# W1 as the stationary operand, so that g leaves PSUM transposed; mean and Dn rows spread from SBUF; four homes for y

### Which function is being tuned?

```python
h = relu(layernorm(x))                                  # layer 1
agg = (adj @ h) / maximum(adj.sum(-1), 1e-6)
x = x + relu(concat([h, agg]) @ W.T)

h = relu(layernorm(x))                                  # layer 2, hidden width 512
H = (adj != 0); Dn = 1 / (H @ adj[0]); Be = 1 / H.sum(axis=0)
conv(v, W, b) = Dn * (H @ (Be * (H.T @ (v @ W.T)))) + b
g = relu(conv(h, W1, b1))
y = conv(layernorm(g) * gamma + beta, W2, b2)
x = x + (y + h)
```

### What was edited?

hidden keeps blocks of W1 stationary and streams uT, so that PSUM holds g with the hidden units on partitions; the transposes of g are gone. Dn can then no longer be applied as one scalar for each partition: it multiplies uT in PSUM, from a row spread over all partitions by two DMAs. b1 is a scalar of each partition in ScalarE's relu. The variance of g comes from squares about a shift: GpSimd adds the squares of the four hidden blocks, two narrow matmuls sum them over partitions, and two more columns of W2_hi give the mean. The row of means is kept in SBUF instead of DRAM. A is formed for graph b+2 instead of b+1, QV is done in two parts, adjT and y have four buffers instead of two, and the fill holds what step(g0) did.

```diff
 def hidden(g):
-    for c in range(NC):
-        product(ps_w1(g)[c], three(
-            lambda f: uT_hi[:, f, part(c)], lambda f: uT_lo[:, f, part(c)],
-            lambda f: W1_hi[:, f, :], lambda f: W1_lo[:, f, :])).then_inc(w1out_ready, 1)
+    for h in range(2):
+        if h == 1 and g.plus(-1).exists and not late(g):
+            pe.wait_ge(qf_ready, g.plus(-1).count(NC))
+        for j in range(2):
+            o = 2 * h + j
+            i = product(ps_g(g)[h][:, j, :], three(
+                lambda f: W1_hi[:, f, part(o)], lambda f: W1_lo[:, f, part(o)],
+                lambda f: uT_hi[:, f, :], lambda f: uT_lo[:, f, :]))
+        i.then_inc(w1out_ready, 1)
-def g_transposed(g_, c):
-    for o in range(HC):
-        i = pe.transpose(ps_gT[c][:, o, :], g[:, c, part(o)], ident[:, :])
-    i.then_inc(gT_ready, 1)
+def square_mean(g):
+    pe.wait_ge(square_sum_ready, g.count(1))
+    pe.wait_ge(shift_sq_ready, g.count(1))
+    for c in range(NC):
+        i = pe.matmul(ps_q[c][:, F + 2:F + 4], square_sum[:, part(c)], per_hidden[:, 0:2],
+                      start=True, stop=True)
+    i.then_inc(square_mean_ready, 1)
 def q_raw(g, c):
     if c == 0:
...
+    elif not late(g):
+        pe.wait_ge(squares_ready, g.count(NC))
+    q_half(g, c, 0)
+    q_half(g, c, 1)
 # TensorE, one step
 def step(b):
-    uT(b); R(first); A(first, 0); hidden(b); A(first, 1); y_out(done)
-    g_transposed(b, 0); g_transposed(b, 1); QV(ahead); q_raw(b, 0); q_raw(b, 1)
+    uT(b); square_mean(done); R(first); A(ahead); QV(ahead, 0); hidden(b)
+    y_out(done); QV(ahead, 1); q_raw(b, 0); q_raw(b, 1)
 # ScalarE
-def relu_g(g_, c):
-    act.activation(g[:, c, :], g[:, c, :], ACT.Relu, accum_out=gsum[:, c:c + 1])
-def squares_3(g_):
-    for c in range(NC):
-        i = act.activation(squares[:, c, :], g[:, c, :], ACT.Square, scale=HID ** -0.5,
-                           bias=nmean3[:, c:c + 1], accum_out=var3[:, c:c + 1])
+def relu_g(g, h):
+    act.wait_ge(w1out_ready, g.count(NC, h + 1))
+    for j in range(2):
+        i = act.activation(ps_g(g)[h][:, j, :], ps_g(g)[h][:, j, :], ACT.Relu,
+                           bias=b1_s[:, 2 * h + j:2 * h + j + 1])
+def squares_3(g, h):
+    act.wait_ge(gT_lo_ready, g.count(NC, h + 1))
+    act.activation(squares[:, 2 * h:2 * h + 2, :], ps_g(g)[h], ACT.Square, bias=neg_shift[:, 0:1])
+# ScalarE's step, behind the hidden product: relu_g(b, 0); gT_high(b, 0); relu_g(b, 1);
+# gT_high(b, 1); squares_3(b, 0); h_2(first); h2_high(first); squares_3(b, 1)
 # VectorE
-def conv1(g_, c):
-    dve.scalar_tensor_tensor(out=g[:, c, :], in0=ps_w1(g_)[c][:, :], scalar=Dn[g_.slot4][:, c:c + 1],
-                             in1=b1_bc[:, :], op0=ALU.mult, op1=ALU.add)
+def scale_uT(g):
+    dve.wait_ge(dn_spread[g.slot], g.dn_count())
+    dve.tensor_tensor(by_chunk(ps_uT(g)), by_chunk(ps_uT(g)),
+                      node_row(dn_bc[g.slot]).unsqueeze(1).to_broadcast([P, NC, NC, P]), ALU.mult)
+def var_3(g):
+    for c in range(NC):
+        i = dve.tensor_scalar(var3[:, c:c + 1], ps_q[c][:, F + 2:F + 3], shift_sq[:, c:c + 1], 0.0,
+                              ALU.subtract, ALU.max)
 # GpSimd
+def sum_squares(g):
+    pool.tensor_tensor(pair_sum[:, :, :], squares[:, 0:2, :], squares[:, 2:4, :], ALU.add)
+    pool.tensor_tensor(square_sum[:, :], pair_sum[:, 0, :], pair_sum[:, 1, :], ALU.add)
 # SyncE
+def store_dn(g):
+    sp.dma_start(dn_row_s[g.slot][:, :], Dn[g.slot4][:, :])
+def spread_dn(g):
+    sp.dma_start(dn_bc[g.slot][:, :], dn_row_s[g.slot][:, :].unsqueeze(1).to_broadcast([1, P, N]))
```

More of the change, by code:

```diff
@@ L339, in wab_low, with w2_centre @@
                                    ALU.subtract).then_inc(wab_ready, 1)
-            def w2_centre(o):
-                pool.tensor_tensor(W2c[:, o, :], W2g[:, o, :], w2_mean[:, :], ALU.subtract).then_inc(w2_centred, 1)
+            def w2_centre():
+                pool.wait_ge(w2_mean_ready, 1)
+                pool.wait_ge(w2g_ready, 1)
+                for o in range(HC):
+                    i = pool.tensor_tensor(W2c[:, o, :], W2g[:, o, :], w2_mean[:, :], ALU.subtract)
+                i.then_inc(w2_centred, 1)
             def w2_low():
@@ L410, in y_part @@
+                pool.tensor_tensor(y[g.slot4][:, :, :], x1b[:, :, :], h2[:, :, :],
                                    ALU.add).then_inc(ypart_ready, 1)
+            def sum_squares(g):
+                pool.wait_ge(squares_ready, g.count(NC))
+                pool.tensor_tensor(pair_sum[:, :, :], squares[:, 0:2, :], squares[:, 2:4, :],
+                                   ALU.add).then_inc(pair_sum_ready, 1)
+                pool.wait_ge(pair_sum_ready, g.count(1))
+                pool.tensor_tensor(square_sum[:, :], pair_sum[:, 0, :], pair_sum[:, 1, :],
+                                   ALU.add).then_inc(square_sum_ready, 1)
@@ L470, in drain @@
                 rstd_last(1)
-            run(pool, step, [fill, lambda: step(g0)], drain)
+            run(pool, step, [fill], drain)
         @block.scalar
@@ L585, in step @@
             def step(b):
-                done, first, ahead = b.plus(-1), b.plus(1), b.plus(2)
-                if b.exists:
-                    uT_high(b)
-                if first.exists and done.exists:
-                    B_low(first)
+                done, first, ahead, far = b.plus(-1), b.plus(1), b.plus(2), b.plus(3)
+                if done.exists:
+                    shift_squares(done)
+                if ahead.exists:
+                    hT_high(ahead)
+                    B_low(ahead)
+                uT_high(b)
+                if ahead.exists:
+                    A_high(ahead, 0)
+                    A_high(ahead, 1)
+                    adj_high(ahead)
                 if done.exists:
@@ L650, in fill @@
                 Q_copy(g1, 1)
+                A_high(g1, 0)
+                A_high(g1, 1)
                 cb_copy()
-                B_high(g1)
+                shift_copy()
+                w2_scale()
                 hT_high(g2)
+                uT_high(g0)
+                w2_high()
+                V_high(g2, 0)
+                Q_copy(g2, 0)
+                B_high(g2)
+                relu_g(g0, 0)
+                gT_high(g0, 0)
+                adj_high(g2)
+                relu_g(g0, 1)
+                gT_high(g0, 1)
+                squares_3(g0, 0)
+                h_2(g1)
+                squares_3(g0, 1)
+                h2_high(g1)
+                A_high(g2, 0)
+                A_high(g2, 1)
+                V_high(g2, 1)
+                Q_copy(g2, 1)
+                Be_high(g3)
+                B_high(g3)
             def drain():
+                shift_squares(z0)
                 uT_high(z1)
-                B_low(z2)
                 q_high(z0, 0)
@@ L673, in drain @@
                 relu_g(z2, 0)
+                gT_high(z2, 0)
                 relu_g(z2, 1)
-                gT_high(z2, 0)
                 gT_high(z2, 1)
+                squares_3(z2, 0)
+                squares_3(z2, 1)
+                shift_last(0)
+                shift_last(1)
                 q_high(z2, 0)
                 q_high(z2, 1)
-            run(act, step, [fill, lambda: step(g0)], drain)
+            run(act, step, [fill], drain)
         @block.vector
@@ L920, in fill @@
                 aggr_1(g2)
-                degrees(g0)
+                degree(g0, 0)
+                degree(g0, 1)
                 deg_rec(g0)
@@ L938, in fill @@
-                Be_high(g1)
+                aggr_1(g3)
                 V_low(g1, 0)
-                Be_low(g1)
+                A_low(g1, 0)
+                A_low(g1, 1)
                 V_low(g1, 1)
+                D_rec(g1)
                 centre_xT(g2)
-                B_low(g1)
+                D_n(g1)
+                scale_uT(g0)
+                H_T(g2)
+                hT_low(g2)
                 uT_low(g0)
-                degrees(g1)
+                degree(g1, 0)
+                degree(g1, 1)
@@ L971, in fill, with sum_squares_last @@
-                V_low(g2, 1)
-            def stats_3(c):
-                dve.wait_ge(g_ready, z2.count(NC, c + 1))
-                dve.bn_stats(stats3[:, c, :], g[:, c, :]).then_inc(stats3_ready, 1)
-            def aggr_3(c):
-                dve.bn_aggr(mv3[:, c, :], stats3[:, c, :]).then_inc(mv3_ready, 1)
+                V_low(g2, 1)
+                A_low(g2, 0)
+                A_low(g2, 1)
+                D_rec(g2)
+                D_n(g2)
+                centre_xT(g3)
+            def sum_squares_last(h):
+                dve.wait_ge(squares_ready, z2.count(NC, h + 1))
+                dve.tensor_tensor(pair_sum[:, h, :], squares[:, 2 * h, :], squares[:, 2 * h + 1, :],
+                                  ALU.add).then_inc(pair_last_ready, 1)
+                if h == 1:
+                    dve.wait_ge(pair_last_ready, 2)
+                    dve.tensor_tensor(square_sum[:, :], pair_sum[:, 0, :], pair_sum[:, 1, :],
```

(134 more changed lines are left out.)

622 lines of the change are left out of this document (328 added, 294 removed).

### What did one profiled run look like?

One profiled execution on the slowest core, in us unless ns is written; L12 is line 12 of the kernel. 1 busy time (PEld: TensorE's weight loads), 2 busy tenths in 40 slices (PEclk: granted clock), 3 DMA queues, 4 the chain that ended last, 5 costly groups with the idle time before them and its releaser, 6 DMA issues.

```text
span 494.3 us, 10978 instructions
## 1 busy us (share of the span) xinstructions
PE 481.2 (97%) x3264; PEld 443.6 (90%) x3264; DVE 426.1 (86%) x1326; ACT 382.0 (77%) x992; POOL 323.1 (65%) x506
## 2 busy tenths in 40 slices
PE   6989999999999999999999999999999999999986
PEld 5778999999999999999999999999999999999975
DVE  4787889888889988888988888898888899888875
ACT  2677787788878778888777887877888787788762
POOL 3685666676666677666667666666766667777533
PEclk9899999999999999999999999999999999999999
DMA  8342554535454445344354445534444536532001
GB/s 268 114 76 28 95 94 77 75 69 88 82 90 79 91 68 73 76 92 93 78 76 76 80 86 87 85 82 73 74 85 80 91 89 83 68 63 43 23 23 42
DMA packets 48725, 39.75 MB, mean 80 GB/s; under 512 B 10816, under 2 KB 48064, under 8 KB 48704
## 3 DMA queue, kind: packets, MB, share of 16 engines
q1 hardware_dynamic: 48704, 39.50, 43.7%
HBM read 31.07 MB, written 8.42 MB: 80 GB/s over the span
## 4 chain that ended last, share of the span: by engine, by line
PE 90%; DVE 3%; POOL 2%; ACT 2%; issue 1%; DMA 1%; SPq 0%; DVEq 0%; POOLq 0%; ACTq 0%
PE bank L1048 79%; PE bank L1147 5%; PE bank L1113 3%; PE bank L1107 3%; DMA WabT_raw<-WabT 1%; POOL W_lo L347 1%; POOL W2c L342 1%; DVE hT_lo L726 0%; ACT h L551 0%; ACT W2g L490 0%; DVE g L706 0%; ACT g L535 0%; DVE h_lo L691 0%; DVE gT_lo L691 0%; POOL y L405 0%
## 5 line engine op out<-in xcount | busy, mean ns | idle before, releaser
L377 POOL TENSOR_TENSOR h_lo<-h,h_hi 128x512 fp32r<-128x512 f32 x29 | 37.6, 1296 | 70.9 <-ACT h_hi L557 70.9
L1048 PE MATMUL bank<-W_hi,gT_hi 128*128 128x256 f32 x256 | 72.5, 283 | 1.1 <-DVE gT_lo L691 1.0
L1048 PE MATMUL bank<-W_lo,gT_hi 128*128 128x256 f32 x256 | 72.4, 283 | 0.0
L1048 PE MATMUL bank<-W_hi,gT_lo 128*128 128x256 f32 x256 | 72.4, 283 | 0.0
L535 ACT ACTIVATE g<-g 128x512 f32<-128x512 f32 x64 | 40.5, 632 | 23.5 <-DVE g L706 20.7
L519 ACT ACTIVATE gT_hi<-bank 128x512 fp32r<-128x512 f32 x64 | 38.4, 601 | 25.7 <-PE bank L1147 25.7
L1048 PE MATMUL bank<-Wab_hi,hT_hi 128*128 128x512 f32 x128 | 53.6, 419 | 2.6 <-DVE hT_lo L726 2.6
L706 DVE SCALAR_TENSOR_TENSOR g<-bank,Dn,b_bc 128x512 f32<-128x512 f32 x64 | 48.1, 751 | 6.1 <-PE bank L1048 3.3
L691 DVE TENSOR_TENSOR uT_lo<-bank,uT_hi 128x512 fp32r<-128x512 f32 x32 | 22.1, 691 | 35.2 <-ACT uT_hi L523 35.2
L1048 PEld LDWEIGHTS bank<-W_hi,gT_hi 128*128 128x128 f32 x256 | 49.0, 191 | 3.2 <-issue 1.9
L1048 PE MATMUL bank<-Wab_lo,hT_hi 128*128 128x512 f32 x128 | 51.2, 400 | 0.0
(11 more groups left out here) (133 smaller groups left out, 1759.5 us busy)
## 6 DMA issues: line engine op xcount, KB each, us to landing
x_s<-x SPq DMA_DIRECT2D x32, 256.0 KB
xT_s<-xT SPq DMA_DIRECT2D x32, 256.0 KB
adjT_s<-adjT SPq DMA_DIRECT2D x32, 256.0 KB
out<-y SPq DMA_DIRECT2D x31, 256.0 KB, 2.2
mean_bc<-mean_rows SPq DMA_DIRECT2D x29, 128.0 KB, 4.9
WabT_raw<-WabT SPq DMA_DIRECT2D x2, 256.0 KB, 5.3
W2T_raw<-W2T SPq DMA_DIRECT2D x1, 512.0 KB, 5.5
W1T_raw<-W1T SPq DMA_DIRECT2D x1, 512.0 KB, 6.4
```

The lines of the kernel that those rows point to most:

```text
L377: pool.tensor_tensor(h2_lo[:, :, :], h2[:, :, :], h2_hi[:, :, :].bitcast(F32), ALU.subtract).then_inc(h2_lo_ready, 1)
L1048: i = pe.matmul(out_[:, 0:rhs.shape[-1]], lhsT, rhs, start=n == 0, stop=n == len(pairs) - 1)
```

### What were the times without the change?

| quantity | value |
|---|---|
| median of 3 runs | 494.74 us (494.43 to 495.01) |
| the profiled execution's own time | 496.4 us |
| its span | 494.3 us |
| PE busy | 481.2 us (97%), 3264 matmuls |
| PEld (weight loads) busy | 443.6 us (90%) |
| DVE busy | 426.1 us (86%) |
| ACT busy | 382.0 us (77%) |
| POOL busy | 323.1 us (65%) |
| PE's share of the chain that ended last | 90% |
| DMA | 39.75 MB, 80 GB/s over the span |

### What happened to the run time?

The kernel now needs 2.3% more time.

The changed kernel takes 505.78 us (median of 4 runs, 505.73 to 507.68); the kernel before took 494.88 us (median of 4, 494.43 to 497.72) beside it. The ratio is 1.0226 with a 95% interval of 1.0196 to 1.0257: slower, clear of the spread of the runs, by about 2%. Ratios in this document leave out runs over 1.5% above the fastest of the same kernel. The profiled span grew from 494.3 to 503.6 us, by 9.3 us. The profiled execution of the kernel before took 496.4 us, 1.5 us above its median, and so the spans differ by less than the medians (10.9 us).

What follows compares the result with a forecast made beforehand. TensorE was taken to bound the kernel: −0.47 us a graph, −15 us over 32 graphs, gave 480 us, and 2 us for start and end made 482 us, with 475 to 491 us for 8 times in 10.

Steps and rivals of the forecast that it cites:

- a step shorter by 0.47 us: Sum per graph on TensorE: transposes −0.79, hidden +0.10, narrow matmuls +0.20, added W2 columns +0.02 us; −15 us over 32 graphs.
- The strongest way to the other side: In q's second half, waiting for both halves' squares: if handovers stall TensorE 0.7 us a graph, the kernel takes 504 us.
- TensorE bounds the kernel: From 60 to 240 us TensorE is busy all 180 us; work leaving its queue counts in full unless another engine takes over.
- The transposes cost 0.79 us and hidden rises from 2.74 to 2.84 us: On TensorE, eight transposes of g go, saving 0.79 us a graph; hidden as 24 matmuls of 256 columns costs 0.10 more.
- The narrow matmuls cost 0.20 us like two transposes: On TensorE, two narrow matmuls for the squares cost at most what two transposes do, an estimated 0.20 us a graph.
- A stall of a tenth or two in q's second half: TensorE waits there for squares, 4.6 us on ScalarE against 4.3 on TensorE; a tenth or two at most, as pieces overlap.
- VectorE stays about as full: VectorE, busy 161.59 of 180 us, trades two passes over g for one over uT, so its load hardly changes.
- GpSimd gets about 2 us a graph more and has room: GpSimd, busy 123.57 of 180 us, takes on about 2 us more a graph and had room for it.
- The ends cost 2 us more: Longer start (a row of Dn, a longer fill) and the last graph's variance together add 2 us to the kernel.

### Why was the prediction wrong?

The forecast was 482 us, 475 to 491 us, from a step shorter by 0.47 us, and the time was 505.78 us. The strongest way to the other side that it named (q's second half waits for the squares, 504 us) is near in time by luck: it priced that stall at 0.7 us a graph and put all of the loss in it, while the trace shows 0.34 us there and the rest in the narrow matmuls and in the start and the end.

**The main cause.** The step did not get shorter: 14.54 us after, 14.53 us before. The eight transposes gone give 0.79 us back. Narrow matmuls take 0.46 us of it, and 0.34 us goes to a wait behind ScalarE, with the small terms (hidden +0.08, QV and A −0.09) cancelling. Most of that −0.09 belongs to the transposes: the second matmul of QV came 0.32 us behind the first there (211.66 and 211.98 us), where 0.23 us are usual. The wait is one of two that hold the step equally long: the second half of q waits in its PSUM bank for the squares of g, and the narrow matmuls wait for GpSimd's sum of them. With both waits taken away and all of TensorE's work kept, the step was 14.24 us (the forecast's would be 14.06) and the span 495.1 instead of 503.6 us; with the first taken away alone it was 14.58 us, with the second alone 14.53 us. On top of a step that brought nothing, the start and the end of the kernel grew by 9.1 us, and with the steps' 0.2 us these are the 9.3 us by which the span is longer.

**The steps of the prediction:**

- TensorE bounds the kernel, and what leaves its queue counts in full as long as no other engine takes its place: right for the kernel before, wrong after the change. This is the step that failed first. The condition was judged by busy shares, and ScalarE and GpSimd do have room (152.66 and 142.46 of 180 us). What took TensorE's place was not a full engine but a loop: on TensorE the second half of q, uT, the narrow matmuls, R, A, QV and the first half of hidden (207.77 to 216.60 us), then eight operations in a row on ScalarE (216.60 to 222.26 us), and back to the second half of q at 222.31 us. Its sum, 14.54 us, is the step.
- The transposes cost 0.79 us and hidden rises from 2.74 to 2.84 us: right; hidden measured 2.82 us.
- The narrow matmuls cost 0.20 us like two transposes: mis-sized. They are four instructions in the trace, take 0.38 us, and the matmul behind them starts 0.08 us late: 0.46 us.
- A stall of a tenth or two in q's second half, put at nothing in the sum: mis-sized, it was 0.34 us. The mechanism was right. The forecast set 4.6 us on ScalarE against 4.3 us on TensorE behind the hidden product. The trace has 4.22 us (218.04 to 222.26) against 4.27 us (217.81 to 222.08), so ScalarE's pieces did come shorter, and the stall lies in the hand-overs, which the sum left out. The relu starts 0.23 us behind the start of the first matmul that follows hidden on TensorE (hidden's last one shows as ending at 217.98 us), the second half of q starts 0.05 us behind the last squares, and the matmul after its first starts 0.23 instead of 0.12 us later. No other wait of the same chain was looked for; the one through GpSimd (h_lo 1.29, pair_sum 1.30, square_sum 0.74 us) closes within 0.05 us of the same length and kept the step at 14.58 us when the first was gone.
- VectorE stays about as full: right, 161.59 us before and 160.74 us after in that stretch. GpSimd gets about 2 us a graph more and has room: its load rose by 1.5 us a step (142.46 − 123.57 over 12.4 steps), and there is room in its busy time, but not in the order of its work.
- The ends cost 2 us more: mis-sized, they cost 9.1 us. The start grew by 6.4 us. TensorE stood 2.96 us before A of graph 3, because x of graph 5 was loaded behind the store of graph 4's means in SyncE's queue, and its granted clock was 0.71 from 50 to 55 us behind that, between the levels of 1.2 and 2.4 GHz. With that load issued first, TensorE's wait was 0.76 us, the clock in those 5 us was 1.00, and the span 501.2 us: 2.4 us of the 6.4. How the other 4.0 us of the start divide was not tried. By the starts of uT, 1.87 us are lost before the first graph's (28.52 instead of 26.65 us); the profile shows waits of 1.14 us (A of graph 1 for A_lo) and 1.77 us (uT of graph 0 for h_lo), and clocks of 0.82 and 0.83 from 25 to 35 us. The end grew by 2.7 us, with waits of 1.61 us for the last q_lo, 0.90 us for the last uT_lo and 0.64 us for a sum of squares (the kernel before has waits of 1.03 and 0.69 us there); this was read and not tried.

**What it was not.** The DMA engines are busier after the change, 0.75 instead of 0.47 in the steps, but they don't set the step: with both waits taken away it was 14.24 us at a DMA share of 0.77. With the rows sent through DRAM again the queue's share was 39.0% instead of 66.8% of the span, and the kernel took 568.43 us, where SyncE's queue stood 3.1 us a graph behind the store of the means into DRAM.

### What carries over to other kernels?

Taking work off the busiest engine pays only down to the length of the next loop of dependences, and a loop crosses engines that all look as if they had room: add up one full round through every hand-over, bank reuse included, before you count the gain. When a wait is taken away and the time stays, look for a second loop of the same length; test the waits singly and together, with the busy engine's work unchanged. Price very small matmuls from rows of very small matmuls, and read the fill's DMA queue in its program order, where one early wait delays every load behind it.

### What did the runs show of the hardware?

**A tiny VectorE operation can wait for a long GpSimd one.** cnt is 128x2 elements and took a median of 169 ns in the kernel before and 815 ns after. In the step shown here it ran beside GpSimd's addition of b2, VectorE first, GpSimd second:

```profile
204.95 0.82 DVE L931 TENSOR_SCALAR cnt<-cnt 128x2 f32<-128x2 f32 x1
205.68 0.68 DVE L782 TENSOR_TENSOR gT_lo<-bank,gT_hi 128x512 fp32r<-128x512 f32 x1
```

```profile
204.45 1.29 POOL L444 TENSOR_TENSOR x1b<-x,b_bc 128x512 f32<-128x512 f32 x1
```

It ends at 205.77 us and GpSimd's addition at 205.74 us, and gT_lo, which q needs, stands behind it. The same holds in all 28 graphs from the fifth on: cnt starts at different points of the addition, takes 0.64 to 0.94 us, and ends 0.01 to 0.03 us behind it. In the kernel with the rows in DRAM it once started late in the addition (VectorE first, GpSimd second) and took 0.20 us:

```profile
233.57 0.20 DVE L934 TENSOR_SCALAR cnt<-cnt 128x2 f32<-128x2 f32 x1
```

```profile
232.45 1.29 POOL L447 TENSOR_TENSOR x1b<-x,b_bc 128x512 f32<-128x512 f32 x1
```

In the kernel without the narrow matmuls it once stood clear of the addition, at 62.09 us, and took 0.17 us. Not every GpSimd operation holds it: in the kernel before it ran beside GpSimd's rstd of 128x2 elements (212.54 to 213.23 us) from 212.72 us, in 0.17 us. The Trainium skill, "Advanced Engine Details and Errata", section "VectorE Performance Modes", says that "The second Vector SBUF port is shared with GPSIMD" and that the two-port modes and GpSimd instructions block each other. The equal ends beside the addition agree with that; the 0.17 us beside rstd show no such wait, and which mode cnt runs in no trace shows.

**A small row takes longer into DRAM than into SBUF.** SyncE's queue waited 157.8/29 = 5.4 us a graph for a 1 KB row in DRAM in the kernel before, while the row of means lands in SBUF in 2.4 us and the row of Dn in 2.0 us after the change, by the medians in the list of DMA issues. The Trainium skill, "DMA: Bandwidth & Descriptors", section "Anatomy of one DMA — SWDGE (gpsimd) path", gives for transfers issued from GpSimd a fixed cost of about 2 us, puts most of it down to the target memory's receipt of the write, and calls HBM the heaviest. The rows here are issued from SyncE; the SBUF figures are of that size and the DRAM one lies well above it, and what the time is made of no run here shows.

**A row spread from one SBUF partition keeps the DMA engines busier than one spread from DRAM.** The changed kernel and the one with the rows in DRAM moved the same 57632 packets and 43.34 MB in that queue. Their share was 66.8% of 503.6 us, 336 us, with the rows in SBUF, and 39.0% of 570.2 us, 222 us, with the rows in DRAM; the kernel before, which spreads one row a graph and from DRAM, has 43.7% of 494.3 us, 216 us. So nearly all of the busier DMA comes from where the two rows lie, and not from there being a second one.
